# The lower bound of the sums of squares: a Relu with biases on ScalarE in place of a maximum on VectorE

### Which function is being tuned?

```python
def l2norm(t):
    return t / jnp.maximum(jnp.linalg.norm(t, axis=-1, keepdims=True), 1e-12)

def attn_layer(x, Wqkv, qs, ksc, Wo):
    ...
    q = l2norm(q) * qs
    k = l2norm(k) * ksc
    ...
    q = q * cos * scale + rotate_half(q) * sin * scale
    k = k * cos * inv + rotate_half(k) * sin * inv
    out = local_attention(q, k, v)
    ...
```

### What was edited?

The constant tile `least` becomes two columns, 1e-19 and -1e-19. VectorE's maximum goes. ScalarE instead computes Relu(sum - 1e-19) into `norms`, and the Ln that follows adds 1e-19 as its bias. The wait that the buffer `norms` needs moves to ScalarE, VectorE's sum waits for the Relu that read its tile before, and the counts of the constants' semaphore go up by one.

```diff
-        least = new.sb("least", [P, HEADS])
+        least = new.sb("least", [P, 2])
...
-        CONSTS = 30
+        CONSTS = 31
...
-            pool.memset(least[:, :], 1e-19).then_inc(const_ready, 1)
+            pool.memset(least[:, 0:1], 1e-19).then_inc(const_ready, 1)
+            pool.memset(least[:, 1:2], -1e-19).then_inc(const_ready, 1)
...
             def sum_squares(s, k, g):
                 i = TPB * s + k
                 wait(dve, squared, 4 * i + 2 * g + 2)
+                wait(dve, clamped, 2 * i + g - 1)
                 dve.tensor_reduce(sum_sq[:, g, :], squares[:, :, :].rearrange("p b (h e) -> p (b h) e", e=DH),
                                   AX.X, ALU.add).then_inc(sumsq_ready, 1)
-                wait(dve, sumsq_ready, 2 * i + g + 1)
-                wait(dve, qk_ready, 2 * i + g - 1)
-                dve.tensor_tensor(norms[:, g, :], sum_sq[:, g, :], least[:, :], ALU.max).then_inc(clamped, 1)
...
             def rnorm(i, g):
+
+                wait(act, sumsq_ready, 2 * i + g + 1)
+                wait(act, qk_ready, 2 * i + g - 1)
+                act.activation(norms[:, g, :], sum_sq[:, g, :], ACT.Relu, bias=least[:, 1:2]).then_inc(clamped, 1)
                 wait(act, clamped, 2 * i + g + 1)
-                act.activation(norms[:, g, :], norms[:, g, :], ACT.Ln).then_inc(logged, 1)
+                act.activation(norms[:, g, :], norms[:, g, :], ACT.Ln, bias=least[:, 0:1]).then_inc(logged, 1)
                 wait(act, logged, 2 * i + g + 1)
                 act.activation(norms[:, g, :], norms[:, g, :], ACT.Exp, scale=-0.5).then_inc(rn_ready, 1)
```

More of the change, by code:

```diff
@@ L345, in _ @@
             pool.memset(places[:, :], 0.0).then_inc(const_ready, 1)
-            pool.wait_ge(const_ready, 9)
+            pool.wait_ge(const_ready, 10)
             pool.affine_select(out=centre[:, :], in_=centre[:, :], compare_op=ALU.not_equal, fill=1.0 - 1.0 / P,
@@ L356, in _ @@
                 part = mask[rows, 1:2, :] if w % 2 else mask[rows, :, :]
-                pool.wait_ge(const_ready, 10 + w)
+                pool.wait_ge(const_ready, 11 + w)
                 pool.affine_select(out=part, in_=part, compare_op=ALU.is_ge, fill=NEG, base=0,
@@ L363, in _ @@
                 part = mask[rows, 1:2, :] if w % 2 else mask[rows, :, :]
-                pool.wait_ge(const_ready, 14 + w)
+                pool.wait_ge(const_ready, 15 + w)
                 pool.affine_select(out=part, in_=part, compare_op=ALU.is_ge, fill=NEG, base=WINDOW,
@@ L373, in _ @@
                     part = mask[rows, v:v + 1, 0:WINDOW]
-                    pool.wait_ge(const_ready, 18 + 4 * n + v // 2)
+                    pool.wait_ge(const_ready, 19 + 4 * n + v // 2)
                     pool.affine_select(out=part, in_=part, compare_op=ALU.is_ge, fill=NEG, base=0,
@@ L377, in _ @@
                 part = mask[rows, 2:3, WINDOW:SEEN]
-                pool.wait_ge(const_ready, 20 + 4 * n)
+                pool.wait_ge(const_ready, 21 + 4 * n)
                 pool.affine_select(out=part, in_=part, compare_op=ALU.is_ge, fill=NEG, base=0,
                                    pattern=[[0, 1], [1, WINDOW]], channel_multiplier=-1).then_inc(const_ready, 1)
-                pool.wait_ge(const_ready, 21 + 4 * n)
+                pool.wait_ge(const_ready, 22 + 4 * n)
                 pool.memset(mask[rows, 0, WINDOW:SEEN], NEG).then_inc(const_ready, 1)
@@ L384, in _ @@
                 part = places[DH * u:DH * u + WINDOW, WINDOW:P].rearrange("p (w r) -> p w r", r=WINDOW)
-                pool.wait_ge(const_ready, 26 + 2 * u)
+                pool.wait_ge(const_ready, 27 + 2 * u)
                 pool.affine_select(out=part, in_=part, compare_op=ALU.not_equal, fill=1.0, base=0,
@@ L389, in _ @@
                 part = places[DH * u + WINDOW:DH * u + DH, 0:WINDOW]
-                pool.wait_ge(const_ready, 27 + 2 * u)
+                pool.wait_ge(const_ready, 28 + 2 * u)
                 pool.affine_select(out=part, in_=part, compare_op=ALU.not_equal, fill=1.0, base=0,
```

### What did one profiled run look like?

How to read it: one execution, slowest core, us unless ns; L and a number is a source line. 1 busy time by engine, 2 the same in 40 slices (tenths; PEclk the granted TensorE clock), 3 DMA queues, 4 the chain that set the end, 5 groups by cost and what they waited for, 6 DMA issues and landing times. The chain is left out here.

```text
span 4632.4 us, 162662 instructions
## 1 busy us (share of the span) xinstructions
PE 4085.0 (88%) x70368; PEld 2727.7 (59%) x70368; DVE 3576.8 (77%) x5200; ACT 2456.7 (53%) x4238; POOL 2181.3 (47%) x1272
## 2 busy tenths in 40 slices
PE   7999599999999999997489999999999999785638
PEld 4555366666666666665256666666666666574426
DVE  5666688988898898886388988898888888455453
ACT  4655356666666666664246666666666665341111
POOL 0000366666666666663066666666666666121202
PEclk9999899999999999998599999999999999797859
DMA  0000233333333334331033343333334333000000
GB/s 28 20 19 20 72 107 107 98 107 104 99 106 105 107 98 111 104 96 45 14 98 102 98 111 107 107 98 103 104 98 109 107 107 84 9 4 16 3 16 10
DMA packets 235819, 353.89 MB, mean 76 GB/s; under 512 B 35968, under 2 KB 117616, under 8 KB 228976
## 3 DMA queue, kind: packets, MB, share of 16 engines
q1 hardware_dynamic: 235120, 343.60, 27.6%
HBM read 141.08 MB, written 1.05 MB: 31 GB/s over the span
## 5 line engine op out<-in xcount | busy, mean ns | idle before, releaser
L398 POOL TENSOR_TENSOR ffn_qk<-ffn_cos_part,ffn_sin_part 128x1024 f32<-128x1024 f32 x384 | 903.9, 2354 | 310.3 <-DVE ffn_sin_part L449 309.4
L404 POOL TENSOR_TENSOR ffn_qk<-ffn_qk,ffn_norms 128x1024 f32<-128x1024 f32 x384 | 730.4, 1902 | 341.9 <-ACT ffn_norms L557 341.9
L634 PE MATMUL ffn_ps_f<-ffn_w_qk,ffn_R 128*128 128x512 f32 x1536 | 751.3, 612 | 25.1 <-POOL ffn_places L391 11.1
L444 DVE TENSOR_TENSOR ffn_cos_part<-ffn_ps_f,all_table 128x1024 f32<-128x1024 f32 x384 | 470.0, 1224 | 220.3 <-ACT ffn_squares L550 214.7
L411 POOL TENSOR_TENSOR ffn_probs<-ffn_probs,ffn_inv_sum 128x1024 f32<-128x1024 f32 x192 | 365.2, 1902 | 571.7 <-DVE ffn_inv_sum L488 571.7
L459 DVE TENSOR_TENSOR ffn_norms<-ffn_sum_sq,ffn_least 128x16 f32<-128x16 f32 x384 | 498.8, 1299 | 13.3
L449 DVE TENSOR_TENSOR ffn_sin_part<-ffn_ps_f,all_table 128x512 f32<-128x512 f32 x768 | 490.5, 680 | 0.0
L550 ACT ACTIVATE ffn_squares<-ffn_ps_f 128x512 f32<-128x512 f32 x768 | 440.4, 597 | 83.1 <-PE ffn_ps_f L634 82.4
L644 PEld LDWEIGHTS ffn_ps_t<-all_ident,ffn_qk 128*128 128x128 f32 x3072 | 345.1, 142 | 214.0 <-issue 214.0
L644 PE MATMUL ffn_ps_t<-all_ident,ffn_qk 128*128 128x128 f32 x3072 | 404.7, 275 | 73.0 <-ACT ffn_oT L571 64.2
L455 DVE TENSOR_REDUCE ffn_sum_sq<-ffn_squares 128x16 f32<-128x1024 f32 x384 | 463.7, 1207 | 0.0
(11 more groups left out here) (347 smaller groups left out, 6599.9 us busy)
## 6 DMA issues: line engine op xcount, KB each, us to landing
ffn_values<-ffn_v_rows SPq DMA_DIRECT2D x1248, 128.0 KB, 2.4
ffn_w_qk<-in_Wqkv SPq DMA_DIRECT2D x48, 1024.0 KB, 5.3
ffn_values<-ffn_v_rows SPq DMA_DIRECT2D x576, 64.0 KB, 2.0
ffn_w_v<-in_Wqkv SPq DMA_DIRECT2D x48, 512.0 KB, 5.9
ffn_w_o<-in_Wo SPq DMA_DIRECT2D x48, 512.0 KB, 4.6
ffn_w<-in_W SPq DMA_DIRECT2D x48, 341.0 KB
attn_a_w_pair<-in_a_qkv SPq DMA_DIRECT2D x32, 192.0 KB, 2.4
ffn_w<-in_W SPq DMA_DIRECT2D x48, 128.0 KB
```

The lines of the kernel that those rows point to most:

```text
L398: pool.tensor_tensor(qk[:, g, :], cos_part[:, :], sin_part[:, :], ALU.add).then_inc(summed, 1)
L404: pool.tensor_tensor(view, view, norms[:, g, :].unsqueeze(2).to_broadcast([P, HEADS, DH]), ALU.mult).then_inc(qk_ready, 1)
L444: dve.tensor_tensor(cos_part[:, :].rearrange("p (h e) -> p h e", e=DH), ps_f[:, :].rearrange("p (h e) -> p h e", e=DH), cos, ALU.mult)
L634: pe.matmul(ps_f[:, 512 * (c % 2):512 * (c % 2) + 512], R[:, s % B, P * k:P * k + P], w_qk[:, s % 2, 512 * c:512 * c + 512], start=True, s ...
```

### What were the times without the change?

| what | before |
|---|---|
| median of 3 runs (lowest to highest) | 4637.52 us (4637.48 to 4642.73) |
| profiled execution, its own time | 4634.08 us |
| its span in the profile | 4632.4 us |
| TensorE matmul busy (PE) | 4085.0 us, 88% |
| VectorE busy (DVE) | 3576.8 us, 77% |
| ScalarE busy (ACT) | 2456.7 us, 53% |
| GpSimd busy (POOL) | 2181.3 us, 47% |
| the maximum, VectorE, 128x16, 384 times | 498.8 us, 1299 ns each |
| mean granted clock of TensorE | 0.948 |

### Faster or slower?

Change in run time: -2.3%.

The kernel after takes 4530.64 us in the median of four runs (4528.84 to 4533.38), against 4637.5 us: a ratio of 0.9769, with a 95% interval of 0.9752 to 0.9786. The profiled execution took 4533.38 us, with a span of 4531.7 us and a granted clock of 0.948, as before.

What follows compares the result with a forecast made beforehand. The prediction took TensorE to bound the kernel, with only the gate product's wait to shorten: 48 passes x 0.7 us = 34 us, so 4637.5 - 34 = 4604 us, range 4582 to 4634 in 8 of 10 cases.

Steps and rivals of the forecast that it cites:

- TensorE sets the pace: Where the change acts, TensorE works almost without a gap; nearly all the maximum's 498.8 us on VectorE leaves the end unmoved.
- The maximum is long because it is held up, not because it works: VectorE's maximum ends 0.02 us after GpSimd's addition; without it VectorE reaches the softmax's row maximum about 1.3 us sooner.
- The Exp can come 0.96 us sooner at most: ScalarE's softmax Exp waited for VectorE until 998.41; the copy of the values ahead of it ends at 997.45.
- The gate's wait, 0.7 us per pass: TensorE's gate product waits 0.82 us per four-step pass for a Gelu; 0.7 of it was expected to go.
- the 34 forecast: Total gain in us: two stacks of 24 passes, 48 x 0.7 us off the gate product's wait on TensorE.
- The one regular wait that hangs on VectorE is the gate product's wait for a Gelu: On TensorE, only this wait hangs regularly on VectorE: 13.1 us in 16 waits, 0.82 us per pass.
- 48 x 0.82 = 39 us, a little more: Bound of the gain: the gate product's whole wait, slightly more if the copy behind the Gelus comes sooner.
- The small activation added on ScalarE hardly costs time: A third activation per group, about 0.24 us: free for the keys, mostly taken up by GpSimd's slack for the queries.
- The way to a slower kernel that the prediction weighed: The queries' small activation delays ScalarE's copies, reaching TensorE in 192 steps while the Gelu's wait stays: 4684 us; slower, chance 0.06.

### Why the prediction missed: the mechanism was right, the path was counted at one of three places

**The main cause.** The 107 us come from one instruction: VectorE's two-tensor maximum for the keys, which stood ahead of the softmax and was held until GpSimd's addition had ended. With that maximum still on VectorE, but as a reduction of one tensor that takes 0.19 us in place of 1.30, the kernel took 4529.6 us; with the keys alone moved to ScalarE, 4529.05 us; the change itself took 4530.64 us, where the kernel before took 4637.5 us, and 4638.68 in the runs beside the first two. Moving work to ScalarE is not what paid.

**TensorE sets the pace: held.** The prediction had TensorE work almost without a gap where the change acts. In a pass of four steps it lost 2.17 us to waits before, by the view of its waits over 900 to 2000 us (35.4 us in 1100 / 67.35 = 16.3 passes), and VectorE's 496.5 us of saved time moved the end by 107.

**The maximum is long because it is held up, not because it works: this was right.** In the trace of the kernel before, every one of the 384 maxima ended 0.03 to 0.04 us after a GpSimd operation that had begun before it. With the queries alone moved, 45 of the 192 maxima of the keys, nearly all of the fourth step's, came just ahead of the addition, and took 0.17 us where they had taken 1.82; that kernel took 4608.93 us, 30 us less than before. The Trainium skill's page "SBUF — State Buffer", section "SBUF: two separate sides", says that VectorE and GpSimd share a pair of ports under an exclusive lock, and that a VectorE operation with two SBUF inputs takes part in it against a GpSimd operation that reads SBUF; the trace agrees, with 384 of 384 ending just behind GpSimd, 1.30 us in the median against 0.19 for the reduction.

**"The Exp can come 0.96 us sooner at most": held.** The prediction let the softmax's Exp of the first step move up to the end of the copy of the values, which stands ahead of it in ScalarE's list. After the change this Exp follows that copy without a wait for VectorE in 44 of 48 passes.

**The gate's wait, 0.7 us per pass: held.** The gate product of the second step waits for a Gelu, which stands behind that Exp. The interval from the start of the step's first projection to the start of the gate product fell by 0.68 us, 48 x 0.68 = 33 us, against the 34 forecast.

**"The one regular wait that hangs on VectorE is the gate product's wait for a Gelu": this step failed.** Another regular wait hung on VectorE, and the prediction put it at nothing. The view from which it took the gate's 13.1 us lists a larger one for the same stretch of the kernel before, 900 to 2000 us (total us, times, longest):

```profile
PE ffn_ps_t L644 <- ACT ffn_oT L571: 18.9, 36, 0.6
```

This is TensorE's first transposition of a step, which waits for ScalarE's copy of the attention output. The prediction had that copy in view only behind the Gelus, in the second step, and there the wait stayed, 0.49 us before and after. In the first step of a pass (k = 0) it was 0.62 us, and this one hung on VectorE: the copy stands in ScalarE's in-order list right behind the softmax's Exp of the step before, so when the Exp waits for VectorE the copy is late and TensorE with it. From the start of the step's first projection to the start of the transposition, TensorE took 2.60 us in the first step and 2.13 in the third (k = 2) before, and 1.82 in both after. That is 0.78 and 0.31 us per pass, together 48 x 1.09 = 52 us, more than the gate's 33. That the Exp was the cause was shown apart: with the maximum left as it was and the Exp of three of the four steps moved behind the copy, both intervals fell to the same 1.82 us, though that kernel as a whole took 4813.56 us, since the row sum and the update of the residual came later. The bound "48 x 0.82 = 39 us, a little more" was thus a bound on one wait, not on the change.

**The small activation added on ScalarE hardly costs time: held, though it was sized too small.** The Relu takes 0.30 us and the Ln with its bias 0.31 in place of 0.21, so some 0.4 us are added, not 0.24. They do not show in the time: without them, with the maximum as a reduction on VectorE, the kernel took 4529.6 us against 4530.64. The way to a slower kernel that the prediction weighed, this activation reaching TensorE in all 192 steps, did not come about. The Trainium skill's page "ScalarE: Activation LUTs", section "What ACT_TABLE_LOAD costs", says that each bias or scale read from a [128,1] tile adds about 93 ns; the trace agrees, 308 ns against 209 for the Ln.

**What stays open.** The passes give 48 x 1.88 = 90 us, 1.88 us being what a whole pass of 67.35 us lost. From TensorE's first instruction of a stack to its first one behind it, the first stack took 1685.9 us before and 1631.2 after, the second 1684.9 and 1634.0: together 105.6 us. So some 15 us more lie where the stacks fill and empty. The second stack's first 141 us, about two passes in which the pipeline fills, became 10.9 us shorter, where two later passes became 3.8 shorter. TensorE's listed waits fell by 8.5 us there, the transposition's for the copy from 4.1 us to none listed, the scores' from 3.4 to 0.8. What share each of them has was not tried. With the keys alone moved the two stacks took 1632.5 and 1634.8 us, so this part too comes with the keys' maximum.

### What carries over to other kernels?

Price an instruction that is held by where its engine's list goes next, and follow every list that waits on it: each later entry of an in-order list inherits the delay, whatever it computes. A row of waits names only the last releaser; before calling a wait inherent, look at what stood ahead of that releaser and what it waited for. And where a small two-tensor operation on VectorE always ends just behind a GpSimd operation, change its form first: a reduction over pairs gave here all that moving it gave, 4529.6 us against 4530.64.

### What did the runs show of the hardware?

The 128x16 maximum of two SBUF tensors took 0.17 us when it began 0.04 us before GpSimd's addition (the kernel with the queries alone moved) and 0.65 to 1.83 us when it began during one (the kernel before, 384 cases); a reduction of 128x32 to 128x16 took 185 to 188 ns in 384 of 384 cases beside GpSimd. That a hold hangs on so small a difference in order had not been expected: moving only the queries' maximum changed which of the two engines came first at k = 3, and gave 30 us without touching the instruction that was held.
